# One prologue block for constants, edges and first projection, and one-hot comparisons that read their numbers from PSUM

## The diff under test

`constants` and `first_projection` become one block, `prologue`. The loads of x are split by tile groups, each with a semaphore of its own, and issued first; the edge loads and the rows 120 to 124 of x are issued by ScalarE's queue. VectorE normalizes the rows first and treats the edges last; TensorE turns the edges between the second and the third group of products and transposes two groups ahead. The first table is zeroed by three engines in parts of 7000, 4000 and 1500 columns, the second as 32-bit instead of 16-bit words. In `adjacency` the two iotas are copied once into a PSUM bank as f32, and the comparisons read them there. The attention isn't touched by this diff: its code is the same before and after.

```diff
@@ -174,48 +174,6 @@
-def constants(nc, T, S, A):
...
-
 def edges_to_columns(dve, link, T, S):
 
     dve.wait_ge(S.edges_loaded, 48)
@@ -240,9 +198,9 @@
 
     dve.wait_ge(S.prep_transposed, 1)
     for a, columns in enumerate((T.lo_col, T.hi_col, T.dst_col, T.w_col)):
-        dve.tensor_copy(columns, T.ps[:P, a, 0:NCH].rearrange("q (j p) -> q p j", p=NG))
-    dve.tensor_copy(T.base_all, T.ps[:P, 4, 0:NG])
-    link(dve.tensor_reduce(T.further[0:1, 0:1], T.ps[0:1, 5, 0:NG], AX.X, ALU.max))
+        dve.tensor_copy(columns, T.ps[:P, 4 + a, 0:NCH].rearrange("q (j p) -> q p j", p=NG))
+    dve.tensor_copy(T.base_all, T.ps[:P, 4, NCH:NCH + NG])
+    link(dve.tensor_reduce(T.further[0:1, 0:1], T.ps[0:1, 5, NCH:NCH + NG], AX.X, ALU.max))
     link(dve.tensor_copy(T.passes[:], T.further[0:1, 0:1]))
     link(dve.tensor_scalar(T.hi_col, T.hi_col, float(WD), 1.0, ALU.mult, ALU.add))
     dve.sem_inc(S.columns_ready, 1)
@@ -253,50 +211,97 @@
     pe.wait_ge(S.prep_done, 1)
     for a, rows in enumerate((T.lo_row, T.hi_f, T.dst_f, T.wgt)):
         for j in range(CJ):
-            pe.transpose(T.ps[:P, a, j * NG:(j + 1) * NG], rows[:, j, :], T.ident[:NG, :NG])
-    pe.transpose(T.ps[:, 4, 0:NG], T.base_rows, T.ident[:NG, :NG])
-    pe.transpose(T.ps[0:1, 5, 0:NG], T.group_max, T.ident[:NG, :NG]).then_inc(S.prep_transposed, 1)
-
-
-def first_projection(nc, T, S, A):
+            pe.transpose(T.ps[:P, 4 + a, j * NG:(j + 1) * NG], rows[:, j, :], T.ident[:NG, :NG])
+    pe.transpose(T.ps[:, 4, NCH:NCH + NG], T.base_rows, T.ident[:NG, :NG])
+    pe.transpose(T.ps[0:1, 5, NCH:NCH + NG], T.group_max, T.ident[:NG, :NG]).then_inc(S.prep_transposed, 1)
+
+
+def prologue(nc, T, S, A):
+
+    at, ct = T.at.rearrange("p k n -> p (k n)"), T.ct_words
+    BY_ACT, BY_DVE = 7000, 4000
 
     with nc.Block() as block:
 
         @block.gpsimd
         def _(pool):
-            pool.memset(T.at, 0.0)
-            pool.memset(T.ct, 0.0)
+            pool.memset(T.ident[:], 0.0).then_inc(S.const_pool, 1)
+            pool.memset(T.before[:], 1.0).then_inc(S.const_pool, 1)
+            pool.wait_ge(S.const_pool, 2)
+            pool.affine_select(out=T.ident[:], in_=T.ident[:], compare_op=ALU.not_equal, fill=1.0, base=0,
+                               pattern=[[-1, 128]], channel_multiplier=1).then_inc(S.ident_ready, 1)
+
+            pool.affine_select(out=T.before[:], in_=T.before[:], compare_op=ALU.is_gt, fill=0.0, base=0,
+                               pattern=[[1, P]], channel_multiplier=-1)
+            exact = dict(allow_small_or_imprecise_dtypes=True)
+            pool.iota(T.row_iota[:], [[1, 128]], base=0, channel_multiplier=0, **exact)
+            pool.iota(T.cell_iota[:], [[1, WC]], base=0, channel_multiplier=0, **exact)
+            pool.iota(T.win_starts[:], [[WD, WINDOWS]], base=0, channel_multiplier=0, **exact).then_inc(S.starts_ready, 1)
+            pool.iota(T.expert_iota[:], [[1, E0]], base=0, channel_multiplier=0, **exact)
+            pool.iota(T.block_iota[:], [[1, NB]], base=0, channel_multiplier=0, **exact)
+            pool.iota(T.row_starts[:], [[BR, BLOCKS]], base=0, channel_multiplier=0, **exact)
+            pool.iota(T.token[:], [[P, NT]], base=0, channel_multiplier=1, **exact)
+            pool.memset(at[:, BY_ACT + BY_DVE:], 0.0)
+            pool.memset(ct, 0.0)
+
+        @block.sync
+        def _(sp):
+            x_rows = A.x.rearrange("(t p) d -> p t d", t=NT)
+            for g, (t0, n) in enumerate(GROUPS):
+                sp.dma_start(T.x[0:120, t0:t0 + n], x_rows[0:120, t0:t0 + n]).then_inc(S.x_loaded[g], 16)
+            sp.dma_start(T.w_a, A.L0_gnn_W.rearrange("(k p) n -> p k n", k=KD)).then_inc(S.w0_loaded, 16)
+            sp.dma_start(T.w_b, A.L0_ffn_wq.rearrange("(k p) n -> p k n", k=KD)).then_inc(S.wq_loaded, 16)
+            for i, v in enumerate((A.L0_ffn_ln1_g, A.L0_ffn_ln1_b)):
+                sp.dma_start(T.affine[:, i, :], v.rearrange("(o d) -> o d", o=1).to_broadcast([P, D]))\
+                  .then_inc(S.affine_loaded, 16)
 
         @block.vector
         def _(dve):
             link = Chain(dve, S.dve_chain, T.dve_at)
-            edges_to_columns(dve, link, T, S)
-            dve.wait_ge(S.x_loaded, 32)
+            dve.memset(T.ones_bf[:], 1.0)
+            dve.memset(T.ones[:], 1.0).then_inc(S.ones_ready, 1)
+            dve.memset(at[:, BY_ACT:BY_ACT + BY_DVE], 0.0)
             for t in range(NT + 1):
+                for g, (t0, _) in enumerate(GROUPS):
+                    if t == t0:
+                        dve.wait_ge(S.x_loaded[g], 32)
                 if t < NT:
                     row_moments(dve, link, T, T.x, t, S.z_var)
                 if t > 0:
                     dve.wait_ge(S.z_std, t)
                     normalize(dve, link, T, T.rows_a, T.x, t - 1).then_inc(S.z_rows, 1)
+            dve.wait_ge(S.starts_ready, 1)
+            edges_to_columns(dve, link, T, S)
 
         @block.scalar
         def _(act):
-            row_roots(act, T, range(0, 6), S.z_var, S.z_std)
-            for g in range(len(GROUPS)):
-                copy_group(act, T, T.feats, S, 0, g, 2, 4)
-                if g == 0:
-                    row_roots(act, T, range(6, NT), S.z_var, S.z_std)
+            x_rows = A.x.rearrange("(t p) d -> p t d", t=NT)
+            for g, (t0, n) in enumerate(GROUPS):
+                act.dma_start(T.x[120:P, t0:t0 + n], x_rows[120:P, t0:t0 + n]).then_inc(S.x_loaded[g], 16)
+            act.dma_start(T.dst_i, A.dst.rearrange("(p j e) -> p j e", j=CJ, e=EC)).then_inc(S.edges_loaded, 16)
+            act.dma_start(T.src_i, A.src.rearrange("(p j e) -> p j e", j=CJ, e=EC)).then_inc(S.edges_loaded, 16)
+            act.dma_start(T.wgt, A.edge_weight.rearrange("(p j e) -> p j e", j=CJ, e=EC)).then_inc(S.edges_loaded, 16)
+
+            act.wait_ge(S.ones_ready, 1)
+            act.activation(at[:, 0:BY_ACT], T.ones[:P, 0:1].to_broadcast([P, BY_ACT]), ACT.Copy, scale=0.0)
+
+            def product_rows(g):
                 for t in tiles_of(g):
                     act.wait_ge(S.z_done, t + 1)
                     act.activation(T.rows_a[:, t, :], T.ps[:P, t % 2, :], ACT.Copy).then_inc(S.z_copied, 1)
 
+            row_roots(act, T, range(0, 6), S.z_var, S.z_std)
+            copy_group(act, T, T.feats, S, 0, 0, 2, 2)
+            row_roots(act, T, range(6, NT), S.z_var, S.z_std)
+            copy_group(act, T, T.feats, S, 0, 1, 2, 2)
+            product_rows(0)
+            copy_group(act, T, T.feats, S, 0, 2, 2, 2)
+            product_rows(1)
+            product_rows(2)
+
         @block.tensor
         def _(pe):
-            turn_edges(pe, T, S)
-            pe.wait_ge(S.columns_ready, 1)
-            pe.wait_ge(S.w0_loaded, 16)
-            for g in range(len(GROUPS)):
-                transpose_group(pe, T, T.rows_a, S.z_rows, S, 0, g, 2, 4)
+            def products(g):
                 pe.wait_ge(S.tiles_copied, (g + 1) * KD)
                 for t in tiles_of(g):
                     if t >= 2:
@@ -305,6 +310,16 @@
                         last = pe.matmul(T.ps[:P, t % 2, :], T.feats[:, k, t * P:(t + 1) * P], T.w_a[:, k, :],
                                          start=(k == 0), stop=(k == KD - 1))
                     last.then_inc(S.z_done, 1)
+
+            pe.wait_ge(S.ident_ready, 1)
+            transpose_group(pe, T, T.rows_a, S.z_rows, S, 0, 0, 2, 2)
+            transpose_group(pe, T, T.rows_a, S.z_rows, S, 0, 1, 2, 2)
+            pe.wait_ge(S.w0_loaded, 16)
+            products(0)
+            transpose_group(pe, T, T.rows_a, S.z_rows, S, 0, 2, 2, 2)
+            products(1)
+            turn_edges(pe, T, S)
+            products(2)
 
 
 def adjacency(nc, T, S, A):
@@ -351,6 +366,8 @@
     def window(engine, sums, start):
 
         return sums[:, :, bass.ds(engine.snap(start, min_val=0, max_val=LAST_WINDOW), WD)]
+
+    lo_iota, cell_iota = T.ps[:EC, 4, 0:P], T.ps[:EC, 4, P:P + WC]
 
     def products(bank):
         return T.ps[:P, bank, 0:WC].rearrange("p (k d) -> p k d", k=NT)
@@ -397,12 +414,12 @@
                         load_start(dve, starts[b], g0 + (i - 2))
                     dve.wait_ge(S.counts_done, seen + (i + 1))
                     dve.wait_ge(S.weighted_ready, seen + (i + 1))
-                    dve.tensor_tensor(T.sources[:, b], T.lo_iota[:].unsqueeze(1).to_broadcast([EC, CJ, P]),
+                    dve.tensor_tensor(T.sources[:, b], lo_iota.unsqueeze(1).to_broadcast([EC, CJ, P]),
                                       column(T.lo_col, g, P), ALU.is_equal).then_inc(S.sources_ready, 1)
                     if takes_over:
                         add_counts(window(dve, T.ct, starts[b]), seen, i - 2)
                     dve.wait_ge(S.products_done, seen + (i + 1))
-                    dve.tensor_tensor(T.cells[:, b], T.cell_iota[:].unsqueeze(1).to_broadcast([EC, CJ, WC]),
+                    dve.tensor_tensor(T.cells[:, b], cell_iota.unsqueeze(1).to_broadcast([EC, CJ, WC]),
```

(12 more changed lines are left out.)

## The program it belongs to

```python
# x: 1250 x 512; 41,250 edges (src, dst), sorted by dst, with edge_weight
def _L0_gnn_ref(X, W, edge_src, edge_dst, edge_vals):
    Z = jnp.matmul(X, W)
    msg = Z[edge_src] * edge_vals[:, None]
    agg = jax.ops.segment_sum(msg, edge_dst, num_segments=X.shape[0])
    return jax.nn.relu(agg)
def _L1_gnn_ref(x, edge_index, W_l, b_l, W_r, gamma, beta):
    ...
    agg = jax.ops.segment_sum(x[src], dst, num_segments=N)
    deg = jax.ops.segment_sum(jnp.ones_like(dst, jnp.float32), dst, num_segments=N)
    ...
x = x + _L0_gnn_ref(_layernorm(x, axis=-1), L0_gnn_W, src, dst, edge_weight)
x = x + _L0_ffn_ref(...)    # attention with 8 heads, then a mixture of 64 experts, top 2
x = x + _L1_gnn_ref(...)
x = x + _L1_ffn_ref(...)    # a mixture of 8 experts, top 2
```

## Baseline

| | us |
|---|---|
| median of 3 runs (1635.30 to 1647.18) | 1645.67 |
| the profiled execution's own time | 1641.68 |
| its span in the profile | 1640.00 |
| TensorE busy | 1400.9 (85%) |
| VectorE busy | 765.6 (47%) |
| ScalarE busy | 486.5 (30%) |
| GpSimd busy | 268.1 (16%) |

### Profiler output for the unedited kernel

How to read it: one execution, slowest core, us unless ns; L and a number is a source line. 1 busy time by engine, 2 the same in 40 slices (tenths; PEclk the granted TensorE clock), 3 DMA queues, 4 the chain that set the end, 5 groups by cost and what they waited for, 6 DMA issues and landing times. The chain is left out here.

```text
span 1640.0 us, 23835 instructions
## 1 busy us (share of the span) xinstructions
PE 1400.9 (85%) x7657; PEld 919.8 (56%) x7658; DVE 765.6 (47%) x1503; ACT 486.5 (30%) x1191; POOL 268.1 (16%) x355
## 2 busy tenths in 40 slices
PE   0578888998997999999977699999989999649969
PEld 0347776444545666666645566666634555646642
DVE  5639999557215666666645332222232011533421
ACT  0137777001105555555502111111151001211111
POOL 5004444000000000000011122222250000002224
PEclk9999999999999999999987699999999999658997
DMA  5000000002000000000042399999950000623336
GB/s 138 0 1 1 0 0 0 26 0 77 0 4 23 1 1 1 1 1 1 1 144 63 110 331 330 331 323 327 303 135 3 0 0 0 234 61 102 128 97 168
DMA packets 93976, 142.34 MB, mean 87 GB/s; under 512 B 13205, under 2 KB 50475, under 8 KB 93783
## 3 DMA queue, kind: packets, MB, share of 16 engines
q1 hardware_dynamic: 69655, 98.12, 19.5%
q0 software_dynamic: 14976, 26.81, 5.9%
q10 hardware_dynamic: 9280, 16.52, 2.9%
HBM read 115.09 MB, written 26.29 MB: 86 GB/s over the span
## 5 line engine op out<-in xcount | busy, mean ns | idle before, releaser
L1117 PEld LDWEIGHTS ps<-b_r 128*128 128x128 f32 x1024 | 127.9, 196 | 34.4 <-issue 32.8
L869 DVE TENSOR_REDUCE b_row_max<-ps 125x1 f32<-125x1251 f32 x80 | 116.5, 1456 | 60.3 <-PE ps L770 60.3
L1117 PE MATMUL ps<-b_r 128*128 128x78 f32 x1024 | 125.8, 277 | 1.1 <-DVE b_r L1178 1.1
L1126 PE MATMUL ps<-b_r 128*78 128x512 f32 x256 | 122.0, 600 | 0.0
L445 ACT ACTIVATE b_r<-b_r 125x125 f32<-125x125 f32 x330 | 107.7, 389 | 45.8 <-DVE b_r L400 45.7
L473 PE MATMUL ps<-b_r 125*125 125x160 f32 x660 | 119.4, 317 | 0.0
L428 POOL TENSOR_TENSOR b_r<-b_r 125x160 f32 x110 | 82.4, 749 | 163.7 <-ACT b_r L439 162.4
L1021 POOL TENSOR_TENSOR b_x<-b_x,b_r 125x512 f32<-125x512 f32 x10 | 12.7, 1268 | 582.0 <-DVE b_r L967 582.0
L802 PE MATMUL ps<-b_r 125*64 125x125 f32 x1600 | 94.7, 272 | 10.1 <-ACT b_r L833 9.4
L1162 ACT ACTIVATE b_r<-ps,b_r 128x78 f32<-128x78 f32 x128 | 34.7, 323 | 228.9 <-PE ps L1117 228.9
L770 PE MATMUL ps<-b_r 64*125 64x417 f32 (+1 forms) x480 | 96.9, 536 | 6.0 <-ACT b_r L841 4.7
(11 more groups left out here) (252 smaller groups left out, 2237.1 us busy)
## 6 DMA issues: line engine op xcount, KB each, us to landing
b_r<-L_ffn_w SPq DMA_DIRECT2D x128, 512.0 KB, 10.3
y<-b_r ACTq DMA_DIRECT2D x64, 156.0 KB
b_r<-L_ffn_W SPq DMA_DIRECT2D x2, 4096.0 KB, 20.0
y<-b_r ACTq DMA_DIRECT2D x24, 256.0 KB, 2.4
rows<-b_r SPq DMA_DIRECT2D x2, 2400.0 KB
b_x<-x SPq DMA_DIRECT2D x1, 2400.0 KB
out<-b_x SPq DMA_DIRECT2D x10, 240.0 KB
y<-b_r SPq DMA_DIRECT2D x1, 2048.0 KB, 11.1
```

The lines of the kernel that those rows point to most:

```text
L869: link(dve.tensor_reduce(T.row_max[:, slot:slot + 1], T.ps[:P, 3 * h:3 * h + 3, 0:CW], AX.XY, ALU.max))
L1117: last = pe.matmul(T.ps[:, 2 + r % 2, f * CAP:(f + 1) * CAP], T.ew1[r % WS][:, k, f * 128:(f + 1) * 128], T.ex_t[:, r % 2, k, :], start=(k ...
L1126: last = pe.matmul(T.ps[:CAP, 4 + r % 2, :], T.eh[:, r % 2, f, :], T.ew2[r % WS][:, f, :], start=(f == 0), stop=(f == FK - 1))
```

## Expected

The start was taken as a chain ending in TensorE's transposes and products, the adjacency as bound by a never-resting VectorE, with nothing overlapping either: 1645.7 - 37 - 22 = about 1587 us, range 1570 to 1610.

## Measured

The edit saved 4.0% of the run time.

The changed kernel takes 1573.51 us, the median of four runs (1570.76 to 1577.65), against 1641.83 us for the kernel before (four runs, 1635.30 to 1647.18): the medians lie 68.3 us apart, and the ratio of the runs is 0.9601 with a 95% interval of 0.957 to 0.9633, about 4% faster. The profiled spans are 1640.0 and 1570.7 us, 69.3 us apart.

What follows compares the result with a forecast made beforehand.

Steps and rivals of the forecast that it cites:

- minus 37 us for the start: Start: with the blocks merged and rows first, the first comparison moves from 112.0 us to about 75.
- minus 22 for the adjacency: Adjacency: 0.2 us fall away from each of 110 steps, minus 22 us.
- both mechanisms: Start: rows first, without idling or held edge conversions; adjacency: comparisons reading PSUM stop waiting for GpSimd's add.
- rows begin at about 12 us: Start: x should be in and the zeroing over at about 12 us, an estimate, with the rows coming first.
- the first comparison at about 75: End of the start: the first comparison, at 112.0 us before, comes at about 75 us.
- the 4 us of the forecast: Start: TensorE's 44 us chain grows by about 4 us for turning the edges and ends at about 70 us.
- the zeroing over at about 12 us: Start: the zeroing of the tables should be over at about 12 us, an estimate.
- comparison and GpSimd's add wait for each other: Adjacency: comparison takes 0.84 us against 0.54 with GpSimd idle, add 0.76 instead of 0.50; reading PSUM should end it.
- The rival that the narrower type had been the cost: Follow-up's rival, adjacency: f32 instead of int16 counts; in SBUF comparison 0.54 us, step 1.25, about 1573 us; no chance given.
- 1.34 us was forecast for all steps: Adjacency: a step thought free of collisions took 1.34 us, near what TensorE needs, against 1.56 us usually.
- The forecast's strongest way to a slower kernel: PSUM comparisons at 1.3 us, late loads: adjacency loses 50, start gains 20, about 1675 us; slower by over 1%: 0.02.

## Looking back

### Why the prediction was right, and where its sizes were off

The main cause of the measured 68.3 us is that the change takes VectorE's work off its collisions with GpSimd and off the critical path: 39.0 us of the profiled span in the start and 27.05 in the adjacency. With only the comparisons reading PSUM the kernel took 1612.8 us (1638.1 before, in the same session), with only the new start 1602.8, and with both 1573.5.

**The sum.** The forecast was minus 37 us for the start, minus 22 for the adjacency, 1587 us in all, with a range of 1570 to 1610. Measured 1573.5, inside it and near its lower edge. The direction and both mechanisms held. Both terms were too small, by 2 and by 5 us; 3.25 us came from the unchanged rest, which is within the scatter of the runs (7 us in the changed kernel); and the forecast started from a median of 1645.7 us where the kernel before, with one run more, has 1641.8.

**Start, size.** Forecast: rows begin at about 12 us, the first comparison at about 75. Measured: 8.66 and 73.0. TensorE's chain, from the first transpose to the end of the last copy of a product, grew from 44.4 us (62.14 to 106.52) to 48.4 (18.52 to 66.95), as the 4 us of the forecast say, but out of other parts: turning the edges took only 1.7 us (57.79 to 59.44) with TensorE busy before it, and 3.2 us went to waiting for the second group of rows, which the forecast had not priced.

**Start, causes.** Three parts, each with its number, and they overlap, so that they don't add up to the 39.0 us:
- The zeroing beside VectorE's work. Before, two conversions took 10.7 us each next to it and 0.35 us without it. Putting the zeroing back on GpSimd alone in the changed kernel, the second table as 16-bit words again, moved the first comparison by 11.5 us and the time by 9.6.
- The order. Treating the edges first again moved the first comparison by 21.9 us and the time by 20.3, of which 9.5 us is the edges' later landing.
- The barrier and the order of the loads. VectorE's first work on loaded data starts at 8.66 us instead of 19.07. This is read from the two traces; no run undid the merging or the split loads alone.

What the barrier waited for stands in two rows of the kernel before, of SyncE's queue:

```profile
8.83 4.70 SPq L215 DMA_DIRECT2D b_affine<-L_ffn_ln_g  x1
13.57 4.93 SPq L215 DMA_DIRECT2D b_affine<-L_ffn_ln_b  x1
```

SyncE was still issuing loads, the last until 18.50 us, and VectorE, ScalarE and GpSimd began at 19.03 to 19.07. In the kernel before with only its zeroing held back, the last issue ended at 18.14 us and VectorE began at 18.75. So, by these rows, the first block's end waited for the issuing of loads, the last two of which the next block does not use. In the changed kernel SyncE issues until 16.39 us, and nobody waits for it.

The forecast had the zeroing over at about 12 us; it was over at 11.12. Only to move it was not enough: in the kernel before with only the zeroing held back it met the normalizations instead, one of which took 9.63 us, and the time was 1638.5 against 1638.1 us. In the changed kernel the collision is gone because the 12,500 columns of the first table are shared among three engines and the second table is written as 6,258 words instead of 12,500 half words (5.30 instead of 10.72 us): GpSimd is done at 9.57 us, before the first normalization at 12.85. The conversions come later still, at 27.41. ScalarE's part has a price of its own: it lasts until 11.12 us, and the square roots that the normalizations need come behind it. In the changed kernel with all zeroing left to GpSimd the first normalization began at 10.82 us. No run tests a smaller part for ScalarE.

**Adjacency, mechanism.** Forecast: comparison and GpSimd's add wait for each other, and a comparison that reads PSUM does not. This is shown: the source comparison fell from 0.84 to 0.54 us and the add from 0.76 to 0.50, and in a run of the changed kernel with the same f32 numbers in SBUF they were back at 0.84 and 0.76, and the time at 1602.5 us. The rival that the narrower type had been the cost is out.

The Trainium skill, page "SBUF — State Buffer", section "Who interferes with whom", says that a VectorE instruction with two SBUF inputs contends with a GpSimd instruction that reads SBUF, and that one with at most one SBUF input, outside the two-port modes, does not. The trace agrees on both, 0.84 against 0.54 us. It also says that `cast` and `tensor_scalar` can enter a mode with two ports and then block fully against GpSimd; that the conversions took 10.7 us and the normalizations 8.55 and 9.63 us agrees with the blocking. In which mode they ran no row shows.

**Adjacency, size.** The term that was mis-sized is the step: 1.34 us was forecast for all steps, "near what TensorE needs". It was read from a step of the kernel before that was thought free of collisions. It was not. Its cells comparison took 0.72 us where 0.65 is the undisturbed length, and the add beside it 0.78 where 0.50 is:

```profile
119.40 0.78 POOL L428 TENSOR_TENSOR b_r<-b_r 125x160 f32 x1 [0.55 <-POOL b_r L428]
...
119.97 0.72 DVE L405 TENSOR_TENSOR b_r<-b_r 125x480 f32<-125x480 int16 x1
```

Free steps take 1.25 us, every tenth step, where the loop's body ends, about 1.75, the mean is 1.31, and 27 us fell away instead of 22. (From its own 1.56 and 1.34 us the forecast would have had 24; it rounded the difference to 0.2.) A usual step before was:

```profile
195.52 0.84 DVE L400 TENSOR_TENSOR b_r<-b_row_iota,b_r 125x375 f32<-125x375 int16 x1
...
196.29 0.31 DVE L390 TENSOR_TENSOR b_r<-b_r,ps 125x160 f32 x1
196.52 0.64 DVE L405 TENSOR_TENSOR b_r<-b_r 125x480 f32<-125x480 int16 x1
...
197.09 0.84 DVE L400 TENSOR_TENSOR b_r<-b_row_iota,b_r 125x375 f32<-125x375 int16 x1
```

In the changed kernel VectorE's three instructions start 0.45, 0.23 and 0.57 us apart; before, the first distance was 0.77 us and the other two the same. So the whole gain of a step is the 0.3 us of one comparison. VectorE, which has no idle time in a step of 1.25 us, still sets its pace: the products that form the counts start on TensorE 0.15 us after a cells comparison ends (150.96 to 151.11). But TensorE and ScalarE have no idle time in such a step either, so the trace leaves open how much shorter it could still get.

**The other side.** The forecast's strongest way to a slower kernel was a comparison of 1.3 us from f32 in PSUM and late loads. The comparison took 0.54 us, and the work on the first rows began at 8.66 us.

### What to carry to other kernels

When VectorE and GpSimd work side by side, compare an instruction's median with its shortest time in the trace: a busy VectorE may be one that waits inside its instructions. Moving one operand of a two-input VectorE instruction to PSUM ended the collision here, at the cost of two copies (0.29 and 0.32 us, for 220 comparisons); moving a long GpSimd instruction to another time only moves the collision unless VectorE has no such work then. A block that every engine must leave together is as long as its slowest engine, and that may be the one that only issues loads. At a kernel's start, order the work by which data starts the longest chain, and issue the loads in that same order: work that is needed only at the end of the chain can hide beside it, and its data may then land late.

### What the runs showed that was not expected

A held VectorE instruction is not sure to get in between two GpSimd instructions that follow each other. In the kernel before with the zeroing held back, a normalization ended at 43.97 us, at the seam of the two zeroings (the second starts at 43.63), and the next waited for the second; in the changed kernel with both zeroings left to GpSimd, one normalization waited for both and took 13.41 us, and the second zeroing took 10.50 us, where it took 10.79 and 10.72 when a VectorE instruction had ended at its start.

The zeroing costs by the element and not by the byte: on GpSimd 12,500 f32 took 10.52 us, 12,500 uint16 10.72 us, and 6,258 f32 words 5.30 us. VectorE's zeroing of 4,000 f32 columns ran beside GpSimd's two and took 3.39 us by its row, 0.85 ns for a column, about what GpSimd (0.84 ns) and ScalarE (6.04 us for 7,000, 0.86 ns) take; none of the three shows a hold.

The Trainium skill, page "VectorE: DVE Perf Modes", section "Zero memsets can be issued as uint32 (trn2)", says of VectorE that a memset costs by the element whatever the type, so that zeros over narrow types pay when written as 32-bit words; the rows here show the same for GpSimd.
